# One batch split over two cores as six tiles and two, with instruction streams that fork by the parity of the core

### What is the reference?

```python
# x: 4 batches x 1024 tokens x 128; six modulation vectors per batch from silu(c) @ wmod
h  = layernorm(x) * (1 + ca) + sa
# minGRU, over the tokens of a batch
x_in, x_skip = silu(h @ W1 + b1), silu(h @ W2 + b2)          # 128 -> 512
z, h_tilde   = sigmoid(x_in @ Wz + bz), x_in @ Wh + bh       # 512 -> 512 each
s[t] = (1 - z[t]) * s[t-1] + z[t] * h_tilde[t]               # scan along the tokens
x  = x + ga * ((x_skip + s) @ Wo + bo)                       # 512 -> 128
h  = layernorm(x) * (1 + cb) + sb
# block of 256 tokens number k of all uses expert k mod 8
xa = layernorm(h) * g + b;  xa = xa @ attn_w + attn_b + h
y  = gelu(xa @ w1[e] + b1[e]) @ w2[e] + b2[e]                # 128 -> 512 -> 128
out = x + gb * gelu(y @ next_w + next_b)
```

### What was edited?

The constants of the tiles become two roles. EARLY (even cores) owns tiles 0 to 5 of the batch, in three parts of 256 tokens, with gate groups of 512 and 256. LATE (odd cores) has all eight tiles, owns 6 and 7 in parts of 128, with gate groups of 512, 256, 128 and 128. The carried state is no longer multiplied. The last part's expert uses a product of its second weight and next_w (fold); on even cores the other two experts go through contract and apply_next. All engines run one common front, then branch on the parity of the core's number to a stream of their own. Each core now has room and inputs for three experts; the odd core loads only the one it uses. The host gives every core the whole batch.

The cut diff shows the roles, the loads, the TensorE functions that differ and the TensorE streams; VectorE, ScalarE and GpSimd fork in the same form.

```diff
-PARTS = (range(0, 2), range(2, 3), range(3, 4))
...
-GROUPS = (slice(0, N),) + tuple(slice(N + r.start * P, N + r.stop * P) for r in PARTS)
...
+class Role:
+
+
+    def __init__(self, first_tile, parts, groups):
+        self.first_tile, self.parts, self.groups = first_tile, parts, groups
+        self.tiles = parts[-1].stop
+        self.last = len(parts) - 1
+
+    def cols(self, p):
+        return slice(self.parts[p].start * P, self.parts[p].stop * P)
+
+    def width(self, p):
+        return len(self.parts[p]) * P
+
+
+
+EARLY = Role(0, (range(0, 2), range(2, 4), range(4, 6)), (slice(0, N), slice(N, N + SLOT)))
+LATE = Role(6, (range(0, 1), range(1, 2)), (slice(0, N), slice(N, N + SLOT), slice(N + SLOT, N + SLOT + P),
+                                             slice(N + SLOT + P, 2 * N)))
+OWN_TILES = EARLY.tiles
+FOLDED = 2
+
+WHOLE = ("wa", "wn", "dn0", "dn1", "dn2")
...
+            def early():
+                sp.wait_ge(s_skip_psum, 1)
+                for n in ("wo", "up0", "dn0", "up1", "dn1", "up2", "dn2"):
+                    load_weight(n)
+                store(EARLY, 0)
+                store(EARLY, 1)
+                sp.wait_ge(s_stored, 32)
+
+            def late():
+                sp.wait_ge(s_xin_psum, J + 1)
+                for n in ("wo", "up2", "dn2"):
+                    load_weight(n)
+                store(LATE, 0)
+                sp.wait_ge(s_stored, 16)
...
+            odd = sp.partition_id() % 2
+            with sp.If(odd == 1):
+                late()
+            with sp.Else():
+                early()
...
+            def own_plane(j, width):
+                own_bank_free(j)
+                at = slice(N, N + width)
+                product(bank[j][:, 0:width], "w1", 0, plane(j), xm_hi[:, at], xm_lo[:, at], True, True,
+                        low=(s_xm_lo, 3)).then_inc(s_xin_psum, 1)
+
+            def skip_plane(j, home, at):
+                psum = bank[j][:, home:home + at.stop - at.start]
+                product(psum, "w2", 0, plane(j), xm_hi[:, at], xm_lo[:, at], True, True).then_inc(s_skip_psum, 1)
+
+            def block_skip_plane(j):
+
+                own_bank_free(j)
+                pe.wait_ge(s_xm_lo, 3)
+                if j == 0:
+                    pe.wait_ge(s_w_lo["w2"], 1)
+                skip_plane(j, SLOT, slice(N, N + SLOT))
+
+            def front_skip_plane(j):
+                pe.wait_ge(s_skip, j + 1)
+                pe.wait_ge(s_xin, J + j + 1)
+                skip_plane(j, 0, slice(0, N))
+
+            def last_skip_plane(j):
+
+                if j == 0:
+                    pe.wait_ge(s_w_lo["w2"], 1)
+                pe.wait_ge(s_xin, J + j + 1)
+                skip_plane(j, 0, slice(N + SLOT, 2 * N))
...
+            def gate_plane(r, grp, j):
+                k = J * grp + j
+                if grp == 1 and j == 0:
+                    pe.wait_ge(s_xin_lo1, J)
+                pe.wait_ge(s_a, j + 1 if k < J + 2 else k - 1)
+                for i in range(J):
+                    mm = product(gate_bank(r, grp, j), "wz", i, plane(j), xin_hi[:, i, r.groups[grp]],
+                                 xin_lo[:, i, r.groups[grp]], i == 0, i == J - 1)
+                mm.then_inc(s_z_psum, 1)
...
+            def contract(r, p, j):
+                e = homes[r].expert[p]
+                if j == 0:
+                    pe.wait_ge(*((s_folded, 1) if e == FOLDED else (s_raw[f"dn{e}"][0], 16)))
+                    if r is EARLY:
+                        pe.wait_ge(*((s_xa, 2), (s_xa_lo, 2), (s_y, 2))[p])
+                    else:
+                        pe.wait_ge(*((s_up[0], 2), (s_xa, 2))[p])
+                pe.wait_ge(s_up[p], j + 1)
+                mm = nc.tensor.matmul(homes[r].down[p][:, 0:r.width(p)], folded[:, j] if e == FOLDED else raw[f"dn{e}"][:, j],
+                                      up_plane(r, p, j), start=j == 0, stop=j == J - 1)
+                if j == J - 1:
+                    mm.then_inc(s_next_psum if e == FOLDED else s_y_psum, 1)
...
+            def apply_next(p):
+
+                if p == 1:
+                    pe.wait_ge(s_x1, 3)
+                pe.wait_ge(s_y, p + 1)
+                nc.tensor.matmul(homes[EARLY].applied[p][:, 0:SLOT], raw["wn"][:, 0], y[:, p * SLOT:(p + 1) * SLOT],
+                                 start=True, stop=True).then_inc(s_next_psum, 1)
...
+            def early():
+                r = EARLY
+                own_plane(0, SLOT)
+                block_skip_plane(0)
+                own_plane(1, SLOT)
+                block_skip_plane(1)
+                block_skip_plane(2)
+                own_plane(2, SLOT)
+                block_skip_plane(3)
+                own_plane(3, SLOT)
+                front_skip_plane(0)
+                front_skip_plane(1)
+                front_skip_plane(2)
+                front_skip_plane(3)
+                hidden_front(0, 2 * J)
+                mean_of_attention(2 * J)
+                hidden_front(1, 2 * J)
+                hidden_front(2, 2 * J)
+                hidden_front(3, 2 * J)
+                gate_plane(r, 1, 0)
+                hidden_plane(r, 1, 0)
+                gate_plane(r, 1, 1)
+                hidden_plane(r, 1, 1)
+                output_high(r, 0, 0, 0)
+                output_low(r, 0, 0, 0)
+                output_high(r, 0, 0, 1)
+                output_low(r, 0, 0, 1)
+                output_high(r, 0, 0, 2)
+                output_low(r, 0, 0, 2)
+                output_high(r, 0, 0, 3)
+                output_low(r, 0, 0, 3)
+                output_high(r, 1, 0, 0)
+                output_low(r, 1, 0, 0)
+                output_high(r, 1, 0, 1)
+                output_low(r, 1, 0, 1)
+                output_high(r, 1, 0, 2)
+                output_low(r, 1, 0, 2)
+                output_high(r, 1, 0, 3)
+                output_low(r, 1, 0, 3)
+                gate_plane(r, 1, 2)
+                hidden_plane(r, 1, 2)
+                gate_plane(r, 1, 3)
+                hidden_plane(r, 1, 3)
+                next_bias_product(r)
+                turn_h2(r, 0)
+                turn_h2(r, 1)
+                output_high(r, 2, 1, 0)
+                output_low(r, 2, 1, 0)
+                output_high(r, 2, 1, 1)
+                output_low(r, 2, 1, 1)
+                attention(r, 0)
+                fold(r)
+                attention_turn(r, 0)
+                attention(r, 1)
+                output_high(r, 2, 1, 2)
+                output_low(r, 2, 1, 2)
+                output_high(r, 2, 1, 3)
+                output_low(r, 2, 1, 3)
+                expand_high(r, 0, 0)
+                expand_low(r, 0, 0)
+                expand_high(r, 0, 1)
+                expand_low(r, 0, 1)
+                attention_turn(r, 1)
+                contract(r, 0, 0)
+                contract(r, 0, 1)
+                contract(r, 0, 2)
+                expand_high(r, 1, 1)
+                expand_high(r, 1, 0)
+                expand_low(r, 1, 0)
+                expand_low(r, 1, 1)
+                turn_h2(r, 2)
+                contract(r, 0, 3)
+                contract(r, 1, 0)
+                attention(r, 2)
+                turn_x1(r, 0)
+                apply_next(0)
+                contract(r, 1, 1)
+                attention_turn(r, 2)
+                contract(r, 1, 2)
+                contract(r, 1, 3)
+                turn_x1(r, 1)
+                expand_high(r, 2, 0)
+                expand_low(r, 2, 0)
+                expand_high(r, 2, 1)
+                expand_low(r, 2, 1)
+                apply_next(1)
+                contract(r, 2, 0)
+                contract(r, 2, 1)
+                contract(r, 2, 2)
+                contract(r, 2, 3)
+                turn_x1(r, 2)
+
+            def late():
+                r = LATE
+                own_plane(0, N)
+                own_plane(1, N)
+                own_plane(2, N)
+                last_skip_plane(0)
+                own_plane(3, N)
+                last_skip_plane(1)
+                hidden_front(0, J)
+                last_skip_plane(2)
+                last_skip_plane(3)
+                hidden_front(1, J)
+                mean_of_attention(J)
+                hidden_front(2, J)
+                gate_plane(r, 1, 0)
+                hidden_front(3, J)
+                gate_plane(r, 1, 1)
+                hidden_plane(r, 1, 0)
+                hidden_plane(r, 1, 1)
+                gate_plane(r, 1, 2)
+                hidden_plane(r, 1, 2)
+                gate_plane(r, 1, 3)
+                hidden_plane(r, 1, 3)
+                gate_plane(r, 2, 0)
+                gate_plane(r, 2, 1)
+                hidden_plane(r, 2, 0)
+                gate_plane(r, 2, 2)
+                hidden_plane(r, 2, 1)
+                gate_plane(r, 2, 3)
+                hidden_plane(r, 2, 2)
+                hidden_plane(r, 2, 3)
+                gate_plane(r, 3, 0)
+                hidden_plane(r, 3, 0)
+                gate_plane(r, 3, 1)
```

(211 more changed lines are left out.)

1087 lines of the change are left out of this document (517 added, 570 removed).

### What does the profiler show before the change?

One profiled execution on the slowest core, in us unless ns is written; L12 is line 12 of the kernel. 1 busy time (PEld: TensorE's weight loads), 2 busy tenths in 40 slices (PEclk: granted clock), 3 DMA queues, 4 the chain that ended last, 5 costly groups with the idle time before them and its releaser, 6 DMA issues.

```text
span 78.9 us, 2011 instructions; the slowest of 8 cores (78.1 to 78.9 us)
## 1 busy us (share of the span) xinstructions
PE 73.5 (93%) x599; PEld 50.5 (64%) x599; DVE 55.4 (70%) x156; ACT 47.2 (60%) x106; POOL 21.3 (27%) x36
## 2 busy tenths in 40 slices
PE   4995898999999999999999999999999999999960
PEld 1342353446454444454468988999999998978940
DVE  0038692999979985019999996786999989863330
ACT  3311729994330989999964324674093707967940
POOL 5006541954100000993000005063042240550000
PEclk9999999999999999999999999999999999999999
DMA  0797689999700000000000000000000000000012
GB/s 0 234 144 250 126 258 321 342 321 288 290 7 0 0 0 4 0 0 0 0 8 0 0 0 0 0 8 0 4 0 8 0 4 0 0 8 0 4 67 67
DMA packets 3034, 5.45 MB, mean 69 GB/s; under 512 B 336, under 2 KB 976, under 8 KB 3024
## 3 DMA queue, kind: packets, MB, share of 16 engines
q1 hardware_dynamic: 2880, 5.26, 22.6%
q10 hardware_dynamic: 144, 0.07, 0.3%
HBM read 5.06 MB, written 0.26 MB: 68 GB/s over the span
## 4 chain that ended last, share of the span: by engine, by line
PE 84%; DMA 5%; DVE 3%; issue 2%; ACT 2%; DVEq 0%; ACTq 0%
PE bank L891 16%; PE bank L895 16%; PE bank L892 16%; PE bank L957 9%; DMA lead_sb<-lead 5%; PE bank L1125 5%; PE bank L961 4%; PE bank L1017 2%; PE bank L1057 1%; PE bank L1107 1%; PE bank L914 1%; PE bank L1090 1%; PE bank L905 1%; PE bank L1098 1%; PE bank L1037 1%
## 5 line engine op out<-in xcount | busy, mean ns | idle before, releaser
L895 PE MATMUL bank<-xin_lo,wh_hi 128*128 128x128 f16 (+2 forms) x64 | 16.1, 272 | 0.0
L892 PE MATMUL bank<-xin_hi,wh_lo 128*128 128x128 f16 (+2 forms) x64 | 16.1, 272 | 0.0
L891 PE MATMUL bank<-xin_hi,wh_hi 128*128 128x128 f16 (+2 forms) x64 | 16.1, 272 | 0.0
L620 DVE SCALAR_TENSOR_TENSOR bb<-bank,bh,z 128x128 f32<-128x128 f32 (+2 forms) x16 | 7.5, 472 | 6.3 <-PE bank L895 6.3
L423 ACT ACTIVATE z<-bank,lead_sb 128x128 f32<-128x128 f32 (+2 forms) x16 | 7.6, 475 | 6.4 <-PE bank L895 4.9
L312 POOL TENSOR_TENSOR rstd<-var_eps,minus_half 128x2 f32<-128x2 f32 (+1 forms) x10 | 6.9, 694 | 15.8 <-DVE var_eps L576 15.8
L892 PE MATMUL bank<-xin_hi,wz_lo 128*128 128x128 f16 (+1 forms) x48 | 9.9, 237 | 0.0
L895 PE MATMUL bank<-xin_lo,wz_hi 128*128 128x128 f16 (+1 forms) x48 | 9.9, 237 | 0.0
L891 PE MATMUL bank<-xin_hi,wz_hi 128*128 128x128 f16 (+1 forms) x48 | 9.9, 237 | 0.0
L324 POOL TENSOR_TENSOR s_lo<-wh_raw,s_hi 128x256 f16<-128x256 f32 (+1 forms) x7 | 4.4, 633 | 17.5 <-ACT s_hi L436 17.5
L891 PEld LDWEIGHTS bank<-xin_hi,wh_hi 128*128 128x128 f16 x64 | 6.3, 99 | 2.0 <-issue 0.2
(11 more groups left out here) (142 smaller groups left out, 170.4 us busy)
## 6 DMA issues: line engine op xcount, KB each, us to landing
wz_raw<-wz SPq DMA_DIRECT2D x4, 256.0 KB, 6.2
wh_raw<-wh SPq DMA_DIRECT2D x2, 512.0 KB, 9.8
w_raw<-w SPq DMA_DIRECT2D x2, 256.0 KB, 5.5
up_raw<-up SPq DMA_DIRECT2D x2, 256.0 KB, 10.2
dn_raw<-dn SPq DMA_DIRECT2D x2, 256.0 KB, 10.1
mid_sb<-mid SPq DMA_DIRECT2D x1, 384.0 KB, 7.8
lead_sb<-lead SPq DMA_DIRECT2D x1, 272.0 KB, 4.1
lead_sb<-own SPq DMA_DIRECT2D x1, 256.0 KB, 5.8
```

The lines of the kernel that those rows point to most:

```text
L620: nc.vector.scalar_tensor_tensor(out=bb[:, j, at], in0=hidden_bank(grp, j), scalar=bh64[:, j:j + 1], in1=z[:, j, at], op0=ALU.add, op1=ALU ...
L891: nc.tensor.matmul(psum, w_hi[n][:, block, w_cols], v_hi, start=first, stop=False)
L892: nc.tensor.matmul(psum, w_lo[n][:, block, w_cols], v_hi, start=False, stop=False)
L895: return nc.tensor.matmul(psum, w_hi[n][:, block, w_cols], v_lo, start=False, stop=final)
```

### What were the times without the change?

| what | value |
|---|---|
| time, median of 3 runs | 80.03 us (79.95 to 80.4) |
| span of the profiled execution, slowest core | 78.9 us (cores: 78.1 to 78.9) |
| TensorE busy | 73.5 us, 93%, 599 matmul instructions |
| VectorE busy | 55.4 us, 70% |
| ScalarE busy | 47.2 us, 60% |
| GpSimd busy | 21.3 us, 27% |
| the chain that ended last | TensorE 84%, DMA 5%, VectorE 3%, ScalarE 2% |
| granted TensorE clock | 1.000 on every core |
| read from HBM | 5.06 MB, nearly all in the first 27 us |

### What happened to the run time?

The kernel now needs 2.9% more time.

The change makes the kernel slower: 82.63 us (81.83 to 82.81) against 80.06 us, a ratio of 1.029 (95% interval 1.023 to 1.034). The even cores of the profiled run span 79.9 to 81.3 us and the odd ones 77.7 to 78.8 us; before, all spanned 78.1 to 78.9. Times are medians of all executions; ratios leave out executions in which one die ran clearly longer at a lower clock, and a kernel with no others has no ratio.

The account below looks back on a forecast made before the run. TensorE was taken to bound the kernel where the change acts. For the slowest core, about 80.0 - 5.0 (even cores' net work) + 1.5 (against it: fork, wider last block) = 76.5 us; range 74.0 to 79.3.

Parts of the forecast that it names:

- the fork: Branch by core parity on every engine: estimated to cost 0.5 to 1 us on TensorE, with no row for a price.
- The balance of work: TensorE work on both kinds of core: more lost than gained, net -5.0 us on even cores, an estimated -7.5 on odd.
- gate and hidden products: Even cores, six tiles instead of eight: 2 x 96 matmuls of 128 columns go, at 0.056 us each, saving 10.8 us.
- work behind the scan: Even cores gain two tiles of posts: contractions, expansions, output product, transposes and attention, second apply; +5.8 us in all.
- a wider last block: End of even cores: a block 256 wide rather than a tile, its chain longer by perhaps 1 us.
- About -4 us: Odd cores: gain kept from an estimated -7.5 us of TensorE work, after waits of the last chain become idle time.
- a last chain with no work to cover its waits: End of odd cores: waits in statistics, turn, attention, expansion and contraction, before 9.5 us and mostly covered, become idle time.
- The strongest way to the other side: Branch empties instruction queues, vector and scalar queues pace even cores: 3 us forks, 3.5 us waits, 81.5 us; slower 0.08.

### Why was the prediction wrong?

**The main cause is the fork.** With the branch removed on all engines and every core on the even stream, the kernel took 78.57 us on a chip where the change took 83.01 us and the kernel before 80.10 us. The fork therefore costs 3.4 us (fastest against fastest, 78.45 and 81.83) to about 4.2 us (by the ratios to the kernel before, 0.980 and 1.032), and it alone turns a kernel 2% faster than before into one 3% slower. The prediction priced it at 0.5 to 1 us of TensorE time, with no row to rest on, and its sum used the lower end. That is the step that failed: the term was taken too small by about 3 us. The other half of the miss of 6.1 us is waits: without the fork the sum would have given 76.0 us, and the kernel took 78.57, 2.5 us more (further below).

**What the fork's price is made of.** First the jump: the even stream stood in the arm that is jumped to, and TensorE issued nothing there for 1.8 to 2.55 us on the four even cores; with the arms exchanged the gap went to the odd cores (0.5 to 1.5 us, on a chip with a lower clock) and the even cores kept at most 0.37. The odd cores don't have the gap, but from VectorE's last operation to the end of the span they take 3.4 to 3.6 us, where before and without a fork it was 2.0 to 2.3; with the arms exchanged that stretch was 2.7 to 2.8 us on the even cores and 2.0 on the odd ones, so it goes with the arm that must jump over the other at its end. The Trainium skill (Runtime: NRT & Kernel Launch, Instruction fetch mechanics) says that a taken branch whose target lies outside what has been fetched ahead stalls the engine until that page is there; the trace agrees: the gap goes with the arm, and between 19 and 28 us the instruction queues moved five packets on an even core and one on an odd one, with the arms exchanged one and six, and without a fork none. It does not say for which engine each packet was.

Second, ScalarE forks as well and then loads the activation table for SiLU again, 1.28 us, though that table was in place: its first instruction after the fork began at 29.04 us with it and at 25.35 us without, 2.4 us of it for TensorE's late bank and 1.3 for the load. TensorE then waited about 0.5 us for ScalarE on that core and 0.9 us on odd ones. The Trainium skill (ScalarE activation tables: per-element evaluation and per-set limits, Table sets in the compiler and the runtime) says that the compiler places the loads block by block, and the trace agrees: the load is there with the branch and gone without.

Third, behind the idle time the clock fell to its lower level on some of the cores: 0.50 at 27 to 29 us on the slowest core, where products of 256 columns took 0.21 us in place of 0.11. How the 3.4 to 4.2 us divide is shown only in part: on a chip with a lower clock, exchanging the arms shortened the even cores' spans by about 0.5 us, and taking the fork out by some 1.5.

**The balance of work came out close.** Even cores were forecast to lose 10.8 us of gate and hidden products and gain 5.8 us of work behind the scan, net -5.0. On a core with a clock of 0.997, TensorE's busy time fell from 73.6 to 69.2 us, -4.4.

**Waits on the even cores were left out of the sum.** The sum had 1 us for a wider last block, and no other idle time. The close behind the last matmul did grow, by 0.7 us. But the even cores also wait for the sums' low halves from GpSimd and the high ones from ScalarE, 1.7 us of idle time at 47 to 54 us with the fork; without it this wait comes earlier and is as long (1.1 us for the low halves in both), and with smaller ones TensorE idles for 2.2 us behind 23 us, where in the kernel before it had no idle time between 23 and 70 us. So even without the fork only 1.5 us of time was left of the 4.4 us of removed work. This wait isn't free to fill: with 48 gate and hidden matmuls moved ahead of the output products it closed, and 4.1 us of waiting for VectorE's normalised tiles appeared behind it; its even cores spanned 84.2 to 85.4 us, where even cores with the order of the change spanned 79.8 to 80.6 on the same chip.

**The odd cores gained little.** About -4 us was kept for them; their spans went from about 78.4 to between 76.9 and 79.8, most of them near 78, on chips with the clock up. Three things took the rest. The one that was named, a last chain with no work to cover its waits, is there: in 64 to 67 us TensorE was busy for 1.4 of 3 us on one odd core. Behind those waits the clock was 0.50 from 67 to 72 us, and odd cores with a mean clock near 0.945 span 1.5 us more than those at 0.99 or more (78.7 and 77.2 us on average); the sum had nothing for it. And the fork costs the odd cores too: 0.9 us of waiting for ScalarE behind the table load and 1.4 us at the end. By an estimate from these rows an odd core at full clock and without the fork would span about 75 us (77.2 less 2.3), close to the 74.4 that 4 us less than before would be; as it was, the change would have been bound by odd cores close to where all cores were before, even with its even cores at no cost.

**The strongest way to the other side was the right one.** It was put at 81.5 us, with 3 us for the forks, for which the branch would empty the engines' queues, and 3.5 us of new waits, and was given a chance of 0.08. The runs show 3.4 to 4.2 us for the fork and, on a core at nearly full clock, about 2.9 us between the work removed and the time gained without it. The range ended at 79.3 us; the time was 82.63. The range was drawn around a price that nothing supported.

**What wasn't it.** Before, the even cores ran their front on zeros. With real tokens there the kernel before took 80.15 us against 80.16, so the data of the front explain nothing on that chip. On one other chip the stream without a fork ran with the clock at 0.81 for whole stretches on every core of a die and took 80.65 us, 0.1% above before; how much of that is the data stays open, since the zeros were not run on that chip.

### What carries over to other kernels?

Cores that differ by a branch pay for it in the middle of the kernel and again at its end: look for the arm that is jumped to, for an activation table loaded anew behind the branch, for what the clock does after the gap, and for the jump over the other arm. Exchanging the arms moves the cost more than it saves it (about 0.5 us for one kind of core, and the kernel got no faster). The other way is that of the kernel before, to let the data differ in place of the code; forking each engine where it idles anyway was not tried here. A term without a row belongs in the range at several times its first guess. A wait can be filled only if the engine behind it has other work next in its own order.

### What did the runs show of the hardware?

- A fork by core parity in streams of this size stopped TensorE for 1.8 to 2.55 us in the arm jumped to, on three chips whose clock was up before it (0.2 to 1.5 us on one whose clock was lower), and for at most 0.37 us in the other.
- The arm that follows the branch directly pays at its end: from VectorE's last operation to the end of the span 3.3 to 3.7 us on the odd cores of the change, where kernels without a fork take 2.0 to 2.3 us.
- An explicit order that keeps one activation table in place does not carry over a branch: 1.28 us for a table that was already loaded.
- The granted clock took three values: 1.0, 0.5 behind idle time on single cores (2.4 and 1.2 GHz), and 0.81 on all cores of a die at once, as at 24 to 30 us on one chip with TensorE busy throughout. Another chip ran the same kernel without the fork, on the same data, at 0.99 to 1.00 in the executions compared, and a third did with zeros on the odd cores.
